# Attention probabilities of the four larger query tiles: turned by a transposing DMA in place of TensorE

### What does this kernel compute?

```python
q = q + pe
k = k + pe
scores = jnp.einsum('bgqtd,bgksd->bgqts', q, k) / math.sqrt(D)
causal = jnp.tril(jnp.ones((t, t), dtype=bool))
scores = jnp.where(causal, scores, -jnp.inf)
probs = jax.nn.softmax(scores, axis=-1)
out = jnp.einsum('bgqts,bgksd->btgqd', probs, v).reshape(b, t, G * QPG * D)
return out @ wo
```

### Which lines change?

TURN = 4, so UT = 64: units 0 to 63 (tiles 0 to 3) go as before. For units 64 to 127, ScalarE writes the scaled high part in bf16 straight from the exponentials, VectorE the low part by one multiply-and-subtract, both in the layout of queries on partitions, side by side in a ring of four slots. One DMA with transpose per unit, issued by SyncE, brings all 2 x (i + 1) blocks into pT. GpSimd's scaling, TensorE's transposes and the evictions of PSUM fall away for these units. The work after the scores of tiles 4 to 7 is set two steps later. The gate and up weights of the feed-forward part, whose staging buffer the ring takes, are now loaded and split one after the other through half of the old probability buffer; their splits are four steps apart instead of two and begin in tile 6.

```diff
+    TURN = NT // 2
+    UT = TURN * HQ
+    NTURN = 4
...
-        pT = pt_region[:, :].bitcast(BF16).rearrange("p (b w j h n) -> p b w j h n", b=2, w=2, j=NT, h=QPG)
+        pT = pt_region[:, :].bitcast(BF16).rearrange("p (b j w h n) -> p b j w h n", b=2, w=2, j=NT, h=QPG)
...
-        wgu_f = slot(1, 3).rearrange("p (m k n) -> p m k n", m=2, k=KE)
+        p_hl = slot(1, 3).bitcast(BF16).rearrange("p (s j w n) -> p s j w n", s=NTURN, j=NT, w=2)
+        wgu_f = wq_region[:, 2048:4096].rearrange("p (k n) -> p k n", k=KE)
...
+        def base(i):
+            return HQ * i + (2 if i >= TURN else 0)
...
+        def group_at(st_, first, n):
+            for G in range(NGR):
+                k = st_ - first - base(G // NG) - G % NG * QPG
+                if 0 <= k < n:
+                    return G, k
+            return None, None
...
-        WSPLIT = [(NT - 1) * HQ + 1 + 2 * n_ for n_ in range(6)]
+        WSPLIT = [(NT - 2) * HQ + 3 + 4 * n_ for n_ in range(6)]
...
+            for u in range(UT, NU):
+                i, h = unit(u)
+                G = u // QPG
+                sp.wait_ge(p_hi, u - UT + 1)
+                sp.wait_ge(p_lo, u - UT + 1)
+                sp.wait_ge(pv, G - 1)
+                sp.dma_start_transpose(
+                    pT[:, G % 2, 0:i + 1, :, h % QPG, :].rearrange("p j w n -> p (j w) n"),
+                    p_hl[:, u % NTURN, 0:i + 1, :, :].rearrange("p j w n -> p (j w n)")).then_inc(turned[u % NTURN], 16)
+                if u == WSPLIT[1]:
+                    sp.wait_ge(w_lo, 2)
+                    sp.dma_start(wgu_f, d["wu"].rearrange("(k p) n -> p k n", p=P)).then_inc(loaded["wgu"], 16)
...
-                pool.wait_ge(rinv_ready, u + 1)
-                g.tensor_tensor(probs[:, u % 4, 0:w], probs[:, u % 4, 0:w],
-                                rinv[:, u % 4:u % 4 + 1].to_broadcast([P, w]), ALU.mult).then_inc(normed, 1)
+                if u < UT:
+                    pool.wait_ge(rinv_ready, u + 1)
+                    g.tensor_tensor(probs[:, u % 4, 0:w], probs[:, u % 4, 0:w],
+                                    rinv[:, u % 4:u % 4 + 1].to_broadcast([P, w]), ALU.mult).then_inc(normed, 1)
...
-                if LAG <= st_ < NU + LAG:
+                if LAG <= st_ < UT + LAG:
...
+                if UT + 1 <= st_ <= NU:
+                    u = st_ - 1
+                    i, h = unit(u)
+                    act.wait_ge(rinv_ready, u + 1)
+                    if u >= UT + NTURN:
+                        act.wait_ge(turned[u % NTURN], 16 * ((u - UT) // NTURN))
+                    s.activation(p_hl[:, u % NTURN, 0:i + 1, 0, :],
+                                 probs[:, u % 2, 0:(i + 1) * P].rearrange("p (j n) -> p j n", n=P), ACT.Copy,
+                                 scale=rinv[:, u % 4:u % 4 + 1]).then_inc(p_hi, 1)
...
+                if UT + 2 <= st_ <= NU + 1:
+                    u = st_ - 2
+                    i, h = unit(u)
+                    dve.wait_ge(p_hi, u - UT + 1)
+                    if u >= UT + NTURN:
+                        dve.wait_ge(turned[u % NTURN], 16 * ((u - UT) // NTURN))
+                    v.scalar_tensor_tensor(out=p_hl[:, u % NTURN, 0:i + 1, 1, :],
+                                           in0=probs[:, u % 2, 0:(i + 1) * P].rearrange("p (j n) -> p j n", n=P),
+                                           scalar=rinv[:, u % 4:u % 4 + 1], in1=p_hl[:, u % NTURN, 0:i + 1, 0, :],
+                                           op0=ALU.mult, op1=ALU.subtract).then_inc(p_lo, 1)
...
-                G, part = (st_ - 7) // QPG, (st_ - 7) % QPG
-                if 0 <= G < NGR:
+                G, part = group_at(st_, 7, QPG)
+                if G is not None:
                     i, g_ = G // NG, G % NG
+                    if part == 0 and i < TURN:
+                        pe.wait_ge(pT_lo, chunk_end[QPG * G + QPG - 1])
+                    if part == 0 and i >= TURN:
+                        for s_ in range(NTURN):
+                            pe.wait_ge(turned[s_], 16 * (G - UT // QPG + 1))
```

More of the change, by code:

```diff
@@ L233, in build_program @@
         res_read = sem("res_read")
+        p_hi = sem("p_hi")
+        p_lo = sem("p_lo")
+        turned = [sem(f"turned{s}") for s in range(NTURN)]
         w_hi = sem("w_hi")
@@ L292, in chunks, with tile_at @@
             return [(c, min(4, i + 1 - c)) for c in range(0, i + 1, 4)]
+        def base(i):
+            return HQ * i + (2 if i >= TURN else 0)
+        def tile_at(st_, first, n):
+            for i in range(NT):
+                if 0 <= st_ - first - base(i) < n:
+                    return i, st_ - first - base(i)
+            return None, None
[4 more added lines that the diff above has]
+                    return G, k
+            return None, None
         chunk_end = []
@@ L306, in expert_steps @@
             return [(st_ - NU - 6) // 3] if st_ >= NU + 6 and (st_ - NU - 6) % 3 == 0 else []
-        NSTEP = NU + 20
+        NSTEP = NU + 22
         EXPERTS_LEFT = range(len([1 for n_ in range(NSTEP) if expert_steps(n_)]), NT + 3)
         def at(st_, first):
-            i = (st_ - first) // HQ
-            return i if st_ >= first and (st_ - first) % HQ == 0 and i < NT else None
+            return tile_at(st_, first, 1)[0]
         MOD = [(0, 0), (0, 1), (0, 2), (1, 0), (1, 1), (1, 2)]
         MOD_AT = [None] + [NKV + 4 + 5 * n_ for n_ in range(5)]
-        WSPLIT = [(NT - 1) * HQ + 1 + 2 * n_ for n_ in range(6)]
+        WSPLIT = [(NT - 2) * HQ + 3 + 4 * n_ for n_ in range(6)]
         VALS = HPE * E
@@ L372, in _ @@
             sp.dma_start(wr, d["wr"].rearrange("(k p) n -> p k n", p=P)).then_inc(loaded["wr"], 16)
-            sp.wait_ge(scores, 3 * HQ)
-            for m, n in enumerate(("wg", "wu")):
-                sp.dma_start(wgu_f[:, m, :, :], d[n].rearrange("(k p) n -> p k n", p=P)).then_inc(loaded["wgu"], 16)
+            sp.wait_ge(pT_ps, chunk_end[UT - 1])
+            sp.dma_start(wgu_f, d["wg"].rearrange("(k p) n -> p k n", p=P)).then_inc(loaded["wgu"], 16)
             sp.wait_ge(scores, 4 * HQ)
@@ L559, in weights_high @@
                     m, k = n_ // 2, n_ % 2
-                    act.wait_ge(loaded["wgu"], 32)
-                    s.activation(wgu[:, 0, m, k, :], wgu_f[:, m, k, :], ACT.Copy).then_inc(w_hi, 1)
+                    act.wait_ge(loaded["wgu"], 16 * (m + 1))
+                    s.activation(wgu[:, 0, m, k, :], wgu_f[:, k, :], ACT.Copy).then_inc(w_hi, 1)
                 elif n_ == 4:
@@ L574, in attention @@
             def attention(st_):
-                G = (st_ - 11) // QPG
-                if (st_ - 11) % QPG == 0 and 0 <= G < NGR:
+                G, _ = group_at(st_, 11, 1)
+                if G is not None:
                     act.wait_ge(pv, G + 1)
@@ L589, in attention @@
                         act.wait_ge(pT_ps, nh[0] + 1)
-                        s.activation(pT[:, G % 2, 0, c:c + k, h % QPG, :],
+                        s.activation(pT[:, G % 2, c:c + k, 0, h % QPG, :],
                                      psT[:, nh[0] % 2, 0:k * P].rearrange("p (k n) -> p k n", k=k),
@@ L598, in attention @@
                     act.wait_ge(negmax_ready, u + 1)
-                    if u >= 4:
+                    pb = u % 4 if u < UT else u % 2
+                    if u >= UT + 2:
+                        act.wait_ge(p_lo, u - UT - 1)
+                    elif u >= 4:
                         act.wait_ge(pT_ps, chunk_end[u - 4])
-                    s.activation(probs[:, u % 4, 0:w], psS[:, 2 * (u % 2):2 * (u % 2) + 2, :]
+                    s.activation(probs[:, pb, 0:w], psS[:, 2 * (u % 2):2 * (u % 2) + 2, :]
                                  .rearrange("p a n -> p (a n)")[:, 0:w], ACT.Exp,
@@ L875, in weights_low @@
                     dve.wait_ge(w_hi, n_ + 1)
-                    v.tensor_tensor(wgu[:, 1, m, k, :], wgu_f[:, m, k, :], wgu[:, 0, m, k, :], ALU.subtract) \
+                    v.tensor_tensor(wgu[:, 1, m, k, :], wgu_f[:, k, :], wgu[:, 0, m, k, :], ALU.subtract) \
                         .then_inc(w_lo, 1)
@@ L896, in attention @@
                     dve.wait_ge(exp_done, u + 1)
-                    if u >= 4:
+                    if u >= UT + 4:
+                        dve.wait_ge(p_hi, u - UT - 3)
+                    elif u >= 4:
                         dve.wait_ge(normed, u - 3)
                     v.reciprocal(rinv[:, u % 4:u % 4 + 1], rowsum[:, u % 4:u % 4 + 1]).then_inc(rinv_ready, 1)
-                G = (st_ - 11) // QPG
-                if (st_ - 11) % QPG == 0 and 0 <= G < NGR:
+                G, _ = group_at(st_, 11, 1)
+                if G is not None:
                     dve.wait_ge(oT_hi, G + 1)
@@ L919, in attention @@
                         dve.wait_ge(pT_hi, nl[0] + 1)
-                        dst = pT[:, G % 2, :, c:c + k, h % QPG, :]
-                        v.tensor_tensor(dst[:, 1], psT[:, nl[0] % 2, 0:k * P].rearrange("p (k n) -> p k n", k=k),
```

(17 more changed lines are left out.)

### What does the profiler show before the change?

How to read it: one execution, slowest core, us unless ns; L and a number is a source line. 1 busy time by engine, 2 the same in 40 slices (tenths; PEclk the granted TensorE clock), 3 DMA queues, 4 the chain that set the end, 5 groups by cost and what they waited for, 6 DMA issues and landing times.

```text
span 875.9 us, 11714 instructions
## 1 busy us (share of the span) xinstructions
PE 746.7 (85%) x4128; PEld 510.9 (58%) x4168; DVE 644.9 (74%) x1338; ACT 329.4 (38%) x787; POOL 270.8 (31%) x209
## 2 busy tenths in 40 slices
PE   4999987789899999999999987958776876567997
PEld 2444455555466666665655775846555666455776
DVE  4565566767776868768778465989999996548886
ACT  3320045655565646556665132411000000145342
POOL 0000023334344444444443122525444453043000
PEclk8999989999999999999999998978888879669999
DMA  8200000002000000000002300000000101100000
GB/s 330 96 1 28 23 7 1 2 1 97 24 20 1 1 1 1 1 1 1 1 0 75 117 1 1 1 1 1 0 7 7 12 7 19 48 1 1 13 13 25
DMA packets 29945, 21.64 MB, mean 25 GB/s; under 512 B 18448, under 2 KB 26944, under 8 KB 29632
## 3 DMA queue, kind: packets, MB, share of 16 engines
q1 hardware_dynamic: 29888, 20.89, 7.6%
HBM read 18.79 MB, written 2.10 MB: 24 GB/s over the span
## 4 chain that ended last, share of the span: by engine, by line
PE 58%; DVE 27%; issue 8%; ACT 5%; DMA 1%; POOL 0%; SPq 0%; ACTq 0%; DVEq 0%; POOLq 0%
PE psS L1248 30%; PE psO L1248 11%; PE psM L1248 7%; PE psT L1354 6%; DVE q_region L1013 3%; DVE q_region L1057 2%; DVE negmax L911 2%; DVE q_region L1022 2%; PE psT L1248 2%; DVE pt_region L921 1%; DVE wkv_region L904 1%; DVE pt_region L1046 1%; ACT wq_region L601 1%; PE psT L1594 1%; DVE wq_region L1046 1%
## 5 line engine op out<-in xcount | busy, mean ns | idle before, releaser
L443 POOL TENSOR_TENSOR wq_region<-wq_region,rinv 128x128 f32<-128x128 f32 (+7 forms) x128 | 146.7, 1146 | 282.7 <-DVE rinv L899 282.7
L1248 PE MATMUL psS<-k_region,q_region 128*128 128x512 f32 (+5 forms) x704 | 199.2, 409 | 16.1 <-DVE q_region L1212 9.0
L1248 PEld LDWEIGHTS psS<-k_region,q_region 128*128 128x128 f32 (+1 forms) x704 | 99.4, 152 | 72.1 <-issue 50.1
L911 DVE TENSOR_REDUCE negmax<-psS 128x1 f32<-128x128 f32 (+7 forms) x128 | 95.8, 749 | 46.5 <-PE psS L1248 45.8
L590 ACT ACTIVATE pt_region<-psT 128x512 bf16<-128x512 f32 (+3 forms) x192 | 87.2, 489 | 110.2 <-PE psT L1354 109.5
L1248 PE MATMUL psO<-pt_region,v_region 128*128 128x512 bf16 x398 | 106.4, 381 | 21.7 <-DVE wkv_region L904 18.6
L601 ACT ACTIVATE wq_region<-psS,negmax 128x128 f32<-128x128 f32 (+7 forms) x128 | 94.8, 741 | 57.2 <-DVE negmax L911 56.1
L921 DVE TENSOR_TENSOR pt_region<-psT,pt_region 128x512 bf16<-128x512 f32 (+3 forms) x192 | 100.4, 551 | 16.9 <-ACT pt_region L590 16.2
L1248 PE MATMUL psT<-q_region,ident 128*128 128x256 f32 x256 | 75.7, 467 | 30.6 <-DVE q_region L1022 28.9
L1354 PE MATMUL psT<-ident,wq_region 128*128 128x128 f32 x576 | 86.2, 277 | 0.7 <-DVE pt_region L921 0.6
L1248 PEld LDWEIGHTS psT<-q_region,ident 128*128 128x128 f32 x256 | 61.1, 242 | 43.7 <-DVE q_region L1022 32.1
(11 more groups left out here) (204 smaller groups left out, 1085.2 us busy)
## 6 DMA issues: line engine op xcount, KB each, us to landing
wq_region<-in_wq SPq DMA_DIRECT2D x1, 2048.0 KB, 12.6
pt_region<-in_wo SPq DMA_DIRECT2D x4, 512.0 KB, 10.3
k_region<-in_w SPq DMA_DIRECT2D x2, 792.0 KB, 4.9
pt_region<-in_wmod SPq DMA_DIRECT2D x1, 1536.0 KB, 15.8
x<-in_x SPq DMA_DIRECT2D x2, 512.0 KB, 5.8
wkv_region<-in_wkv SPq DMA_DIRECT2D x1, 1024.0 KB, 8.5
pt_region<-in_wmod SPq DMA_DIRECT2D x1, 1024.0 KB, 13.1
q_region<-in_wg SPq DMA_DIRECT2D x1, 1024.0 KB, 4.9
```

The lines of the kernel that those rows point to most:

```text
L443: g.tensor_tensor(probs[:, u % 4, 0:w], probs[:, u % 4, 0:w], rinv[:, u % 4:u % 4 + 1].to_broadcast([P, w]), ALU.mult).then_inc(normed, 1)
L911: v.tensor_reduce(negmax[:, u % 4:u % 4 + 1], psS[:, 2 * (u % 2):2 * (u % 2) + 2, :] .rearrange("p a n -> p (a n)")[:, 0:w], AX.X, ALU.max ...
L1248: return te.matmul(out_, lhsT=lhsT, rhs=rhs, start=start, stop=stop)
```

### What were the times without the change?

| | |
|---|---|
| median of 3 runs | 877.9 us (877.12 to 880.11) |
| span of the profiled execution | 875.9 us |
| TensorE matmul busy | 746.7 us (85%) |
| VectorE busy | 644.9 us (74%) |
| ScalarE busy | 329.4 us (38%) |
| GpSimd busy | 270.8 us (31%) |
| TensorE transposes of probabilities (line 1354) | 576 instructions, 86.2 us |
| High parts by ScalarE (line 590) | 192 instructions, 87.2 us |
| Low parts by VectorE (line 921) | 192 instructions, 100.4 us |
| Scaling by GpSimd (line 443) | 128 instructions, 146.7 us |

### Faster or slower?

Run time went up by 5.7%.

The changed kernel took 927.9 us (median of 4 runs, 924.45 to 932.88) against 878.0 us for the kernel before (median of 4 runs, the three above and one more): 1.0572 times the time, 95% interval 1.0529 to 1.0615. It was forecast 32 us faster and is 50 us slower.

A forecast was written before the change was run, and what follows sets the result against it. For the scores of tiles 4 to 7 it took TensorE (177 us) and VectorE (180 us) as limits, the stretch falling from 245 to about 208 us: 877.9 - 37 + 5 = 846 us, 8 in 10 between 820 and 935 us.

The forecast's parts named there:

- TensorE was the limit before, and its transposes go: Scores of tiles 4 to 7, 225 to 470 us: TensorE busy 235.4 of 245 us; removing 58.6 us leaves about 177.
- VectorE keeps about 180 us of work: Same stretch: two evictions per chunk become one multiply-and-subtract per unit, so VectorE goes from 185.5 to about 180 us.
- Two engines at 177 and 180 us, linked by waits in both directions; I put the stretch at about 208 us.: Scores of tiles 4 to 7: TensorE and VectorE both limit, overlapping imperfectly; 245 us becomes about 208, a gain of 37.
- The transposing DMA, the open price: One transfer per unit of tiles 4 to 7, absent from the earlier trace: 1.5 to 3 us each, just hidden.
- The strongest way to the slower side: Transposing DMA costs by bytes, some 90 GB/s; TensorE waits every group, 326 us for 245, about 960 us; slower overall 0.36.
- The two added steps, 5 us: Two steps added to the pipeline for tiles 4 to 7 were to give back some 5 us of the gain.

### Why was the prediction wrong?

The main cause of the measured outcome: for tiles 4 to 7 the change keeps the exponentials in two buffers, where it had four, so the exponential of a unit waits for the low part of the unit two before it. This puts row maximum, low part and exponential one behind another on two engines, at least 3.81 us for one turn in tile 7, and whatever else stands ahead on either engine makes the turn longer: a step of tile 7 took 5.30 us in the mean, 4.33 us before. ScalarE stood idle 133.4 us in all for that low part. With a plain copy in place of the transposing DMA (932.0 us, as slow as the change and 54 us above the kernel before), a third buffer brought the kernel to 885.7 us: 46 of those 54 us. The third buffer was not tried together with the transposing DMA, and its run also loads and splits the gate and up weights in smaller parts.

- **TensorE was the limit before, and its transposes go.** Right. Of the 58.6 us of transposes 4.9 us are left in the stretch, those of tile 3. But TensorE's busy time fell from 235.4 only to 221.1 us, not to 177 us. Part of it is the clock: a score product of 512 columns took 654 ns in the mean in place of 595 ns, and the granted clock of the stretch fell from 1.00 to 0.87. But 177 us was too low even at full clock: with three buffers, a second bank and a granted clock of 0.98, TensorE was busy 201.4 us. One reason is in rows of the kernel before:

```profile
428.51 1.04 PE L1354 MATMUL psT<-ident,wq_region 128*128 128x128 f32 x8
429.39 1.46 PE L1248 MATMUL psO<-pt_region,v_region 128*128 128x512 bf16 x6
```

A burst of eight transposes counts as 1.04 us, but the value products begin 0.88 us after its start, so some 0.16 us of each burst was no gain (an estimate: 64 bursts, some 10 us).
- **VectorE keeps about 180 us of work.** Right: 180.6 us. The low part over 1024 columns took 1.276 us, 1.225 us was used.
- **"Two engines at 177 and 180 us, linked by waits in both directions; I put the stretch at about 208 us."** This step failed. It allowed some 28 us for waits without following one of them. Two engines that are both lightly busy can still take turns, and the step's length is then the sum over both. Here the bare turn is 1.20 (maximum) + 1.20 (low part) + 1.2 (exponential and the reading of its sum) + 0.2 (reciprocal and hand-overs) = 3.8 us in tile 7. Bare turns alone would have made about 208 us of the four tiles (an estimate from the shortest turns, 2.69 to 3.83 us, 16 of each), 227.4 us before. What failed is that the rest does not run beside them: the high part, the copies of the output bank and the work for other tiles lie in the same turn in most steps (5.87 us in one that has the high part and both copies), TensorE's waits come on top, and the four tiles took 274.3 us. The bare turn could be read from the diff (the ring index u % 2, the wait for p_lo) and from the kernel before (1214 ns for the maximum, 1225 ns for a subtraction, 1115 + 205 ns for the exponential); the rest from the order of each engine's work.
- **A second term was left out: the hand-over of the one output bank.** Once per group of four heads TensorE must wait until ScalarE and VectorE have copied the bank. Before, it waited 8.2 us for that in this stretch. After, 69.3 us over 17 times. A second bank took 26 us off with two buffers and 22 us with three, plain copies in all four. Two causes are seen, and no run isolates either: TensorE's own transposes, which lay ahead of that wait in the same step, are gone; and the copies stand behind the ring of two buffers, for with the third buffer the wait fell from 67.2 to 37.1 us.
- **The transposing DMA, the open price, was priced about right and did not matter.** Forecast were 1.5 to 3 us per unit, hidden. In tile 7 one moved its 512 KB at about 215 GB/s, so in about 2.4 us, and landed 4.1 us after issue in the median of all. Copies of 64 KB in place of 320 to 512 KB left the time at 931.1 us (932.0 us with full ones), and at 886.5 us (885.7 us) with three buffers. The strongest way to the slower side, a DMA at 90 GB/s that makes TensorE wait (960 us), was the wrong mechanism for a slower kernel. The measured time lies inside the stated range of 820 to 935 us, but by luck: the only way to a slower kernel that the forecast described was this one.
- **The two added steps, 5 us.** Not isolated.
- **What the forecast would have needed.** With the third buffer and the second bank, and plain copies, the kernel took 864.0 us, 0.9862 times the time before. The other 18 us to the 846 us forecast are not settled by a run. The stretch then lasts 231.0 us where 208 us were forecast, with TensorE busy for 201.4 us of it, so its work alone leaves little of the forecast gain. In that kernel the longest wait of the engines on the path is ScalarE's for the maximum, 74.0 us over 62 times; the shorter ring of maximum, exponential and reciprocal is still there (about 2.6 us per turn in tile 7), but that it makes the rest is not shown.

The Trainium skill, "Perfetto Trace Analysis", section "Optimization Strategy", says that the same gap, repeated through a stretch on the engine that should be full, can mean that there is too little SBUF or PSUM for the next tile. The trace agrees for the one output bank in PSUM: the gap on TensorE came back once per group, 4.86 us in front of the value products at 465.43 us. The Trainium skill, "Perfetto Trace Analysis", section "Matmuls", advises that independent groups of products rotate through PSUM banks so that one's eviction overlaps the next one's products; this case agrees, with 22 to 26 us.

### What carries over to other kernels?

When work moves from a busy engine to a mix of others, the largest busy time of any one engine gives only a lower bound. Write down for one step which wait ends on which engine, and add up the longest closed loop: where a buffer is reused after n units, the loop is everything between its writing and its last reading, divided by n, and with every engine working in program order the loop also takes in what stands ahead on that engine, step by step and not only in the plainest one. Here the plainest turn (3.8 us) still looked like a gain over 4.33 us; the mean step (5.30 us) did not. And when an operation is taken away, ask which wait it had been covering.

### What did the runs show of the hardware?

A DMA that turns 128 x 128 bf16 blocks between two places in SBUF ran at about 215 GB/s in tile 7, and a plain one in pieces of 256 bytes gave the same time of the kernel (932.0 against 927.9 us, intervals of the ratios overlapping). The transposing one took 1.5 us to issue where the plain one took 0.6 us. The Trainium skill, "DMA: Bandwidth & Descriptors", section "Latency and other measured facts", gives 261 GB/s for a transposing DMA whose middle dimension is not contiguous; the measured rate here is lower, and the measurement decides.

TensorE's granted clock fell after its waits. Stretches of the changed kernel around one hand-over of the bank (columns as above), and the score products in them (start, length):

```profile
460.30:465.40 5.10, 0.28 (x2) 0.00 (x0) 2.41 (x5) 2.73 (x4) 0.00 (x0) 0.88 0.88 177
465.40:471.00 5.60, 5.57 (x10) 2.16 (x11) 2.45 (x4) 2.24 (x3) 0.00 (x0) 0.50 0.44 84
472.00:475.00 3.00, 3.00 (x13) 1.34 (x12) 1.67 (x3) 1.24 (x3) 0.00 (x0) 1.00 0.00 0
```

```profile
465.43 2.29 PE L1310 MATMUL psO<-pt_region,v_region 128*128 128x512 bf16 x5 [4.86 <-DVE wkv_region L956]
467.52 3.62 PE L1310 MATMUL psS<-k_region,q_region 128*128 128x512 f32 x4
...
472.13 1.88 PE L1310 MATMUL psS<-k_region,q_region 128*128 128x512 f32 x4
```

After 4.86 us of idling TensorE ran at half the clock, its level of 1.2 GHz, for the 5.6 us that followed, and four score products took 3.62 us in place of 1.88 us at full clock (2.4 GHz). They stand on the chain, since the next maximum waits for them. So a wait of TensorE costs more than its own length: here 1.7 us more on the score products alone. What the clock cost in all was not isolated.
